# Feed-forward of a decoder layer: all sixteen experts densely, or sorted pairs of token and chosen expert

## What was changed

The 512 x 4 pairs of token and chosen expert of a batch are sorted by expert. VectorE and TensorE count them (one-hot masks, prefix sums by matmul) and give each pair a slot, so that each expert begins on a multiple of 128 slots; 31 blocks of 128 slots hold any choice. GpSimd writes the token rows, each with its pair number in a 129th column, to their slots in HBM by 16 indirect DMAs per batch. The blocks are then read back in groups of four. Per block the whole weights of its expert (514 KB, one load whose address comes from a register) go into one of three buffers, the rows are transposed, and TensorE does four first-layer and four second-layer matmuls, all float32 with 128 columns. GpSimd scatters each block's result by pair number to HBM, and one load per batch brings the four results of every token back, where VectorE sums them with their weights. The high and low split is gone, from the logits too. The tail of batch 1 lies between steps of one block each. The diff, cut to its core:

```diff
+NB = S * TOPK // P + E - 1
+GROUP = 4
+NG = -(-NB // GROUP)
+XC = D + 1
+WN = 2 * F + FC
+WSLOTS, XSLOTS, YSLOTS = 3, 3, 6
+UNUSED = S * TOPK
...
+        SCHEDULE = (["gates0"] + [f"eliminate{k}" for k in range(1, DH)] + ["begin"] + ["step"] * 3 + ["substitute"]
+                    + ["step"] * 5 + ["solutions", "outputs", "step", "gated", "step", "attn_projection", "step",
+                                      "x1", "x1_transposes", "step", "cross_queries"]
+                    + ["maxima0", "maxima1", "maxima2", "step", "maxima3", "maxima4", "maxima5", "step", "maxima6",
+                       "maxima7", "maxima", "scores", "head_rows", "norms", "x2", "step", "x2_transposes", "step",
+                       "logits", "step", "step", "route", "step", "weigh", "step", "gates1"])
+        SCHEDULE += ["step"] * (NB - SCHEDULE.count("step"))
+
+        def y_scatters(n):
+
+            return [(n - k) // YSLOTS + 1 for k in range(YSLOTS)]
...
-            def first_weights(k, e, done):
-
-                sp.wait_ge(s["ws_ready"], done)
-                sp.dma_start(w1_sb[:, k, :], of(w1T, e, "n")).then_inc(ld_w1[k], 16)
-
-            def second_weights(k, e, done, gelus):
-
-                sp.wait_ge(s["gelu_ready"], gelus)
-                sp.dma_start(b1_sb[:, k, :], of(b1T, e, "n")).then_inc(ld_b1[k], 16)
-                sp.wait_ge(s["y_ready"], done)
-                sp.dma_start(w2_sb[:, k, :, :], of(w2T, e, "c n")).then_inc(ld_w2[k], 16)
...
+            sp.wait_ge(s["fill_ready"], 1)
+            for b in range(B):
+                sp.dma_start(xg[b].rearrange("(n p) c -> p n c", p=P), bc(fill[:], 1, NB)).then_inc(s["xg_filled"], 16)
+
+            def weights(b, i):
+                n = NB * b + i
+                if n >= WSLOTS:
+                    sp.wait_ge(s["y_ready"], n - WSLOTS + 1)
+                e = sp.value_load(expert[0:1, b, i:i + 1], min_val=0, max_val=E - 1)
+                sp.dma_start(wt[:, n % WSLOTS, :], wT[bass.ds(e, 1)].rearrange("o p n -> (o p) n")).then_inc(
+                    w_in[n % WSLOTS], 16)
+
+            def rows_in(b, g):
+                k = NG * b + g
+                if k >= XSLOTS:
+
+                    last = NB * ((k - XSLOTS) // NG) + min(GROUP * ((k - XSLOTS) % NG + 1), NB) - 1
+                    for slot, count in enumerate(y_scatters(last)):
+                        if count:
+                            sp.wait_ge(y_out[slot], 16 * count)
+                n0, n1 = GROUP * g, min(GROUP * (g + 1), NB)
+                sp.dma_start(xgs[:, k % XSLOTS, 0:n1 - n0, :],
+                             xg[b][n0 * P:n1 * P].rearrange("(n p) c -> p n c", p=P)).then_inc(xg_in[k % XSLOTS], 16)
+
+            def token_rows(b):
+                for slot, count in enumerate(y_scatters(NB * (b + 1) - 1)):
+                    sp.wait_ge(y_out[slot], 16 * count)
+                if b:
+                    sp.wait_ge(s["fin_ready"], TB)
+                sp.dma_start(ytok.rearrange("p t r d -> p t (r d)"),
+                             yt[b].rearrange("(t p r) d -> p t (r d)", p=P, r=TOPK)).then_inc(s["yt_in"], 16)
+
             sp.wait_ge(s["rep_used"], 2 * NR)
-            for k in range(2):
-                sp.dma_start(w2_sb[:, k, :, :], w2T[k]).then_inc(ld_w2[k], 16)
-            with sp.Fori(1, E // 2 - 1) as i:
-                for k in range(2):
-                    loop_weights(0, i, k)
-            for k in range(2):
-                second_weights(k, E - 2 + k, E - 3 + k, FC * (E - 3 + k))
-                first_weights(k, k, E - 1 + k)
-            with sp.Fori(0, E // 2 - 1) as i:
-                for k in range(2):
-                    loop_weights(1, i, k)
-            for k in range(2):
-                second_weights(k, E - 2 + k, 2 * E - 3 + k, FC * (2 * E - 3 + k))
+            sp.wait_ge(s["kv_ready"], 2 * DH)
+            for b in range(B):
+                sp.wait_ge(s["expert_ready"], b + 1)
+                for i in range(WSLOTS):
+                    weights(b, i)
+                sp.wait_ge(s["xg_done"], 16 * TB * TOPK * (b + 1))
+                rows_in(b, 0)
+                rows_in(b, 1)
+                if b:
+                    token_rows(0)
+                for i in range(WSLOTS, NB):
+                    weights(b, i)
+                    if i % GROUP == 0 and i // GROUP + 1 < NG:
+                        rows_in(b, i // GROUP + 1)
+            token_rows(1)
...
             def logits(b):
                 pe.wait_ge(s["rc_ready"], 1)
-                pe.wait_ge(s["x2L_ready"], b + 1)
-                for t in range(TB):
-                    o, blk = PS[:, 7, t * E:(t + 1) * E], slice(t * P, (t + 1) * P)
-                    mm(o, x2H[:, b, blk], rcH[:], start=True, stop=False)
-                    mm(o, x2H[:, b, blk], rcL[:], start=False, stop=False)
-                    last = mm(o, x2L[:, b, blk], rcH[:], start=False, stop=True)
+                pe.wait_ge(s["x2T_sb"], b + 1)
+                for t in range(TB):
+                    last = mm(PS[:, 7, t * E:(t + 1) * E], x2T[:, t * P:(t + 1) * P], rcomb[:], start=True, stop=True)
                 inc(last, "lg_ready")
+
+            def prefixes(b):
+
+                pe.wait_ge(s["mask_ready"], b + 1)
+                chosen = mask[:].rearrange("p t e -> p (t e)")
+                counts = PS[:, 7, (TB + 1) * E:(TB + 2) * E]
+                for t in range(TB):
+                    mm(counts, onesq[:], mask[:, t, :], start=(t == 0), stop=(t == TB - 1))
+                mm(PS[:, 7, 0:TB * E], before_me, chosen, start=True, stop=False)
+                for t in range(1, TB):
+                    last = mm(PS[:, 7, t * E:TB * E], onesq[:], chosen[:, 0:(TB - t) * E], start=False, stop=(t == TB - 1))
+                inc(last, "prefix_ready")
...
-            def up_chunk(b, u, c, r=0):
-
-                k, n = u % 2, FC * u + c
-                if c == 0:
-                    pe.wait_ge(s["ws_ready"], r + (E * b + u + 1))
-                if b == 0 and n >= 2 or b == 1 and n < 2:
-                    pe.wait_ge(s["gelu_ready"], FC * E * b + n - 1)
-                elif b == 1 and n >= 4:
-                    pe.wait_ge(s["gelu_ready"], r * FC + (FC * E * b + n - 3))
-                o, blk = PS[:, h_bank(b, n), :], slice(c * P, (c + 1) * P)
-                mm(o, w1H[:, k, blk], x2H[:, b, :], start=True, stop=False)
-                mm(o, w1H[:, k, blk], x2L[:, b, :], start=False, stop=False)
-                inc(mm(o, w1L[:, k, blk], x2H[:, b, :], start=False, stop=True), "h_ready")
-
-            def down_block(b, u, t, r=0, bank=None):
-
-                if t == 0:
-                    pe.wait_ge(ld_w2[u % 2], r * 8 + 16 * ((E * b + u) // 2 + 1))
-                    pe.wait_ge(s["gelu_ready"], r * FC + FC * (E * b + u + 1))
-                    if E * b + u >= 2:
-                        pe.wait_ge(s["acc_done"], r * TB + TB * (E * b + u - 1))
+            def transpose_rows(n):
+                b, i = divmod(n, NB)
+                k = NG * b + i // GROUP
+                if i % GROUP == 0:
+                    pe.wait_ge(xg_in[k % XSLOTS], 16 * (k // XSLOTS + 1))
+                if n:
+                    pe.wait_ge(s["xgT_sb"], n)
+                inc(nc.tensor.transpose(PS[:, XT_BANK, 0:P], xgs[:, k % XSLOTS, i % GROUP, 0:D], ident), "xgT_ready")
+
+            def up(n):
+                pe.wait_ge(s["xgT_sb"], n + 1)
+                pe.wait_ge(w_in[n % WSLOTS], 16 * (n // WSLOTS + 1))
+                if n >= 2:
+                    pe.wait_ge(s["gelu_ready"], n - 1)
                 for c in range(FC):
-                    last = mm(PS[:, y_bank(u) if bank is None else bank, t * P:(t + 1) * P],
-                              hid[:, u % 2, c, t * P:(t + 1) * P], w2_sb[:, u % 2, c, :],
+                    last = mm(PS[:, n % 2, c * P:(c + 1) * P], wt[:, n % WSLOTS, c * P:(c + 1) * P], xgT[:, n % 2, :],
+                              start=True, stop=True)
+                inc(last, "h_ready")
+
+            def down(n):
+                pe.wait_ge(s["gelu_ready"], n + 1)
+                if n:
+                    pe.wait_ge(s["ysb_ready"], n)
+                for c in range(FC):
+                    last = mm(PS[:, Y_BANK, 0:D], hT[:, n % 2, c, :], wt[:, n % WSLOTS, F + c * D:F + (c + 1) * D],
                               start=(c == 0), stop=(c == FC - 1))
-                if bank is not None:
-                    inc(last, "last_y_ready")
-                elif t == TB - 1:
-                    inc(last, "y_ready")
-
-
+                inc(last, "y_ready")
+
+            def begin(b):
+
+                for i in range(2):
+                    transpose_rows(NB * b + i)
+                up(NB * b)
+                transpose_rows(NB * b + 2)
+
+            def ffn_step(b, i):
+
+                if i + 1 < NB:
+                    up(NB * b + i + 1)
+                down(NB * b + i)
+                if i + 3 < NB:
+                    transpose_rows(NB * b + i + 3)
...
```

(255 more changed lines are left out.)

219 lines of the change are left out of this document (56 added, 163 removed).

## The computation

```python
x = _layernorm(x + _L0_attn_ref(x, ...))
x = _layernorm(x + _L0_xattn_ref(x, ctx_1024, ctx_1024, ...))
x = _layernorm(x + _L0_ffn_ref(x, ...))

def _L0_ffn_ref(x, keys, w1, b1, w2, b2, rw, rb):   # E, TOP_K = 16, 4; F = 512; D = 128
    diff = x[:, :, None, :] - keys
    dist2 = jnp.sum(diff * diff, axis=-1)
    logits = -dist2 + jnp.einsum('bld,ed->ble', x, rw) + rb
    topv, topi = jax.lax.top_k(logits, TOP_K)
    w = jax.nn.softmax(topv, axis=-1)
    hidden = jax.nn.gelu(jnp.einsum('bld,efd->blef', x, w1) + b1, approximate=False)
    exp_out = jnp.einsum('blef,edf->bled', hidden, w2) + b2
    sel = jnp.take_along_axis(exp_out, topi[..., None], axis=2)
    return jnp.sum(w[..., None] * sel, axis=2)
```

## Where the time went without the edit

| what | value |
|---|---|
| median of 3 runs | 441.46 us |
| the profiled execution's own time | 440.99 us |
| its span | 439.2 us |
| PE busy | 361.1 us (82%) |
| DVE busy | 276.1 us (63%) |
| ACT busy | 190.9 us (43%) |
| POOL busy | 121.7 us (28%) |
| read from HBM | 19.50 MB |

### Profiler output for the unedited kernel

How to read it: one execution, slowest core, us unless ns; L and a number is a source line. 1 busy time by engine, 2 the same in 40 slices (tenths; PEclk the granted TensorE clock), 3 DMA queues, 4 the chain that set the end, 5 groups by cost and what they waited for, 6 DMA issues and landing times.

```text
span 439.2 us, 5922 instructions
## 1 busy us (share of the span) xinstructions
PE 361.1 (82%) x1956; PEld 267.4 (61%) x1956; DVE 276.1 (63%) x529; ACT 190.9 (43%) x323; POOL 121.7 (28%) x111
## 2 busy tenths in 40 slices
PE   8967203685888747999599999989999999999994
PEld 4233001232543235899568789548888999999994
DVE  4899999899897856899972686313453232133214
ACT  3537750012406404444216733765856444444442
POOL 5456800002300000444212222202343344344310
PEclk9999555697969975899989999999999999999998
DMA  6000000001100100032101211101131331232120
GB/s 215 28 0 1 1 0 0 0 0 48 50 0 0 48 1 0 2 97 97 50 3 60 82 48 49 49 1 49 48 97 49 97 96 50 94 96 78 66 72 25
DMA packets 17254, 20.30 MB, mean 46 GB/s; under 512 B 6457, under 2 KB 8401, under 8 KB 17233
## 3 DMA queue, kind: packets, MB, share of 16 engines
q1 hardware_dynamic: 17232, 20.04, 14.7%
HBM read 19.50 MB, written 0.52 MB: 46 GB/s over the span
## 4 chain that ended last, share of the span: by engine, by line
PE 58%; DVE 32%; ACT 5%; issue 4%; DVEq 0%; ACTq 0%
PE PS L559 20%; PE PS L547 6%; DVE tmp L976 6%; PE PS L548 6%; PE PS L549 5%; DVE M L976 5%; DVE Akk L976 4%; PE PS L388 4%; DVE nmx L1123 3%; PE PS L412 2%; DVE Akv L1022 2%; DVE rpiv L1065 2%; PE PS L442 2%; DVE x L1189 2%; PE PS L455 1%
## 5 line engine op out<-in xcount | busy, mean ns | idle before, releaser
L559 PEld LDWEIGHTS PS<-wrep,hid 128*128 128x128 f32 x1024 | 134.4, 192 | 12.1 <-issue 1.1
L798 ACT ACTIVATE hid<-PS,b_sb 128x512 f32<-128x512 f32 x128 | 87.0, 687 | 112.3 <-PE PS L549 112.1
L559 PE MATMUL PS<-wrep,hid 128*128 128x128 f32 x1024 | 135.4, 276 | 0.0
L946 POOL TENSOR_TENSOR w1H<-wrep,onesq 128x512 fp32r<-128x512 f32 x32 | 43.2, 1349 | 272.9 <-PE PS L549 221.5
L547 PE MATMUL PS<-x2H,w1H 128*128 128x512 f32 x128 | 63.5, 496 | 1.6 <-ACT hid L798 1.5
L1189 DVE SCALAR_TENSOR_TENSOR x<-PS,gslot,x 128x128 f32<-128x128 f32 x56 | 15.8, 344 | 59.5 <-PE PS L559 59.5
L368 PE MATMUL PS<-xT_sb,wrep 128*128 128x512 f32 x52 | 29.5, 669 | 27.7 <-DVE rpiv L1065 25.6
L548 PE MATMUL PS<-x2L,w1H 128*128 128x512 f32 x128 | 52.0, 406 | 0.0
L549 PE MATMUL PS<-x2H,w1L 128*128 128x512 f32 x128 | 51.7, 404 | 0.0
L948 POOL TENSOR_TENSOR w1L<-wrep,w1H 128x512 fp32r<-128x512 f32 x32 | 43.9, 1371 | 2.5
L368 PEld LDWEIGHTS PS<-xT_sb,wrep 128*128 128x128 f32 x52 | 9.4, 208 | 41.5 <-DVE rpiv L1065 27.2
(11 more groups left out here) (216 smaller groups left out, 489.2 us busy)
## 6 DMA issues: line engine op xcount, KB each, us to landing
wrep<-in_w1T SPq DMA_DIRECT2D x32, 256.0 KB, 2.8
wrep<-in_w2T SPq DMA_DIRECT2D x32, 256.0 KB, 2.6
const_sb<-in_consts SPq DMA_DIRECT2D x1, 528.0 KB
xT_sb<-in_xT SPq DMA_DIRECT2D x2, 256.0 KB, 2.7
x_sb<-in_xTok SPq DMA_DIRECT2D x1, 512.0 KB
b_sb<-in_b1T SPq DMA_DIRECT2D x32, 2.0 KB, 2.4
out<-x_sb SPq DMA_DIRECT2D x2, 256.0 KB, 2.9
xw_sb<-in_xw SPq DMA_DIRECT2D x1, 256.0 KB, 5.0
```

Of the source, the lines that this page charges most:

```text
L559: last = mm(PS[:, y_bank(u) if bank is None else bank, t * P:(t + 1) * P], hid[:, u % 2, c, t * P:(t + 1) * P], w2_sb[:, u % 2, c, :], sta ...
L798: A(hid[:, u % 2, c, :], PS[:, h_bank(b, n), :], ACT.Gelu, bias=b1_sb[:, u % 2, c:c + 1]).then_inc(s["gelu_ready"], 1)
L946: Gp.tensor_tensor(chunks(w1H), chunks(w1_sb), bc(onesq[:], 1, FC), ALU.mult).then_inc(wh_ready[k], 1)
```

## Forecast, written ahead of the run

Weight loads, not TensorE, were taken to set the block step. Weighing at 314 us, thirteen blocks to 353, then 3 to start, 93 of blocks and 12 at the end gave 461, less ready weights 457 us; range 430 to 492.

## Measured

The edit cost 16.7% of the run time.

The changed kernel takes 516.13 us (median of 4 runs, 512.14 to 519.63) against 442.1 us for the kernel before in the same session: a ratio of 1.167, interval 1.158 to 1.177. It is 74 us slower, and outside the range of 430 to 492 us. The profiled execution took 517.2 us, with a span of 515.4 us.

A forecast was written before the change was run, and what follows sets the result against it.

The forecast's parts named there:

- A block costs 3.0 us because its weights are late, not TensorE's 2.2: Sorted blocks: loading 514 KB of weights into three buffers sets the step, 3.0 us a block, 93 us for batch 1.
- The start: Batch 0's blocks wait for slots and 16 scatters until 205 us; eight blocks then move batch 1's solution transposes to about 232.
- From batch 1's solutions to its weighing, 82 us instead of 98, because less expert work lies there: Batch 1's tail: ten blocks replace half of batch 0's expert work and no longer fill TensorE, so weighing comes at 314 us.
- the routing of batch 1 behind the weighing, under thirteen blocks: After batch 1's weighing: the thirteen remaining blocks of batch 0, 39 us, cover batch 1's routing, until 353 us.
- Behind the tail, 42 us until batch 1's blocks start: Between batch 1's weighing and its blocks: 39 us for thirteen remaining blocks of batch 0, then 3 us to start.
- The end, 12 us: After batch 1's last block: last scatter, read-back, weighted sum, norm and store take 12 us.
- The 4 us I took off for blocks with weights at hand: Whole sum: some blocks find their weights waiting ready, which lowers 461 us to 457 us.

## Review

### Why the prediction was wrong

The direction was right: 74% was given to slower, and the kernel is slower. The size was not: 457 us forecast, 430 to 492 as the range, 516 measured. By the terms of the sum, against the trace, whose span of 515.4 us is 58 us above the forecast:

- **A block costs 3.0 us because its weights are late, not TensorE's 2.2: right, a little small.** The load of a block can be asked for only when the block three before it is done, and it took 4.4 us from there to the first matmul. A step measured 3.2 us on the chain, and the 31 blocks of batch 1 took 102 us instead of 93, 9 us of the 58. That this is the cause was shown by experiment: a fourth buffer alone brought the kernel from 516.1 to 488.7 us, and no loads at all to 458.7 us. TensorE by itself needs 1.90 us a block. The 2.2 came from a row with a mean of 276 ns, which counts each float32 matmul in two overlapping records; the chain had four matmuls in 0.89 us.
- **The start: right.** I had batch 0's blocks begin at 205 us instead of 172, and they began at 208.5; the eight blocks behind took 29.5 us instead of 27.
- **From batch 1's solutions to its weighing, 82 us instead of 98, because less expert work lies there: wrong, and the largest miss, 27 us of 58.** It took 109 us. (The row from which the 98 us were read is VectorE's subtraction of the largest logit. Its counterpart comes after 94 us, and the exponential of the weights 14 us later.) It had two reasons. First, I had read the experts' matmuls in the old tail as its length, since TensorE was busy there nearly all the time, and most of them were filling. Up to the router's logits the old kernel ran 33 quarters of experts, 52 us of TensorE at 1.59 us each, and took 94.8 us; with no expert work at all this stretch still takes 82.0 us, and the new kernel, with eight blocks, 15 us of TensorE, takes 91.7. So 37 us less of expert work gave back 3 us. Second, I had put the routing of batch 1 behind the weighing, under thirteen blocks, and at nothing in the tail. It stands ahead of the weighing, as counts and slots on VectorE and TensorE with blocks around them: from the logits to the transposes of the gates it is 18.9 us where the old kernel needed 8.5, and 15.5 us without any block there. What is worse, with TensorE waiting more the granted clock of the tail fell from 0.98 in the old kernel to 0.85, and to 0.71 with no blocks in the tail, and the tail's own matmuls run slower. The Trainium skill, in "TensorE: Matmul & The Clock Gate", Part 1, says that the clock follows how busy TensorE has been; these traces agree.
- **Behind the tail, 42 us until batch 1's blocks start: 46 measured.** The read of batch 1's first rows stands in SyncE's queue behind a weight load that waits for batch 0's last block, so TensorE idles 5.7 us there. The 4 us I took off for blocks with weights at hand did not come.
- **The end, 12 us: 19.8.** The 1 MB read-back took 5.5 us, the sum, norm and store the rest; I had sized them too small by 8 us.

The main cause of the outcome: **half the rows at twice the price.** Padding each expert to whole blocks of 128 leaves 31 x 128 = 3968 rows instead of the dense 8192, not the 2048 that are chosen. But a block of 128 rows costs 3.2 us, where the dense kernel, which loads an expert's weights once for 512 rows, pays 6.4 us / 4 = 1.6. So batch 1's experts take 102 us against 106, and the change wins 4 us where it should win most. That price is mostly the weights': without their loads the last stage takes 2.1 us a block and the kernel 458.7 us, so they are 57 of the 74 us lost. 27 of the 57 are the shallow buffers (488.7 us with four). The other 30 came back only with the loads left out; how much of them more buffers or another order of SyncE's queue would give is open. With four buffers the DMA engines are 70% busy, at 216 GB/s, and a load lands after 4.5 us instead of 3.5.

The remaining 17 us come from what the change adds around the blocks. Without weight loads the last stage does win 40 us (66 against 106), but it pays 8 until the solutions, 6 in the tail, 30 for the blocks of batch 0 that the tail didn't hide and the wait for batch 1's rows, and 13 at the end. The 6 in the tail are 5 won before the logits and 11 lost between them and the gates, where the routing stands. The sorting scatters explain only a part of the 17: with them left out as well the kernel takes 452.3 us, still 2.1% above the kernel before. Left out alone, with the loads kept, they give up to 19 us (496.6 us, a single time).

Open: how much of the loss in the tail is the clock and how much the waits themselves. Two kernels without weight loads, one with the sorting scatters and one without, have the same instructions on TensorE between solutions and logits, the second on rows of zeros, and took 89.5 and 97.0 us there; the granted clock of the whole tail was 0.86 and 0.78. That fits a loss by the clock, but no run kept TensorE busy with idle work through the tail of the new kernel. The old tail without experts was not run either: the 82.0 us are the new kernel's, at the lower clock. How the time would go with each weight load serving more than one block of the same expert was not tried.

### What to carry to other kernels

Work that fills the waits of another chain costs little, so cutting it gains little (here 3 us for 37 us of TensorE): ask how long the stretch is without it before taking it off the sum. Ask as well on which chain the new bookkeeping stands: counting the pairs made the last part of the tail 10 us longer. When sparsity cuts the rows, look at what is loaded per row: here the rows fell by half while the weights read doubled, and a buffer that is freed only three blocks back turned the landing time into the step. Count the padded rows, not the chosen ones.

### What the runs showed of the hardware

- An indirect DMA of 128 rows of 516 bytes held GpSimd for 0.97 us, and the next began 1.27 us after it, while VectorE did next to nothing. The 16 of batch 0, most of them beside VectorE's eliminations, began 1.51 us apart on average and held GpSimd for up to 1.68. That the wide VectorE work is the reason was not tested.
- Weight loads of 514 KB landed after 3.5 us (median of the run) where the DMA engines were 58% busy in the last stage, and after 4.5 us where they were 70% busy, so loads lengthened each other although the engines were on average not full.
- SyncE's load of a register from SBUF, which gives the address of the weights, took 0.27 us.
- A 4 MB fill of the sorted buffers in HBM at the start (17.6 and 28.2 us to the landing of its halves, median 22.9) was off the path: the logits of batch 0 came within 1 us of where they did before.
